# A two-layer graph kernel: longer DMA runs, more early buffers, and the weight product as three rounded products

## What was changed

- The arrays are laid out anew: a transposed or natural tile is 128 partitions by 2048 float32, so a wide unit and a natural piece is read in runs of 8 KB (2 KB before). The 16 last units now read runs of 2 KB (8 KB before). The bytes stay the same.
- Natural pieces of tiles 1 to 7 go round five places, two of them in the part of `zacc` that is not yet used; the four quarters of tile 0 have four semaphores and no wait between them. The pieces of tiles 1 to 3 are each summed half by ScalarE, half by VectorE. The first unit is loaded in two halves.
- TensorE runs 18 products of the identity before its first unit.
- The weight is rounded to hi and lo, and so is each block of `zacc` but the last; `turn` becomes three rounded products. The buffers are tiles of `y` that are no longer used.
- At the end the last unit goes in two halves, each into a bank of its own, with the product of block 6 and of the first half of block 7 between them.

```diff
-R = 512
+R = 2048
...
+NATS = [(0, 1, 0, 0, 1024), (0, 1, 0, 1024, 2048), (0, 1, 1, 0, 1024), (0, 1, 1, 1024, 2048)]
+for tile in range(1, 12):
+    NATS += [(tile, 1, 0, SUMMED_FROM[tile // TB], 2048), (tile, 1, 1, 0, 2048)]
...
+EARLY = [m for m, piece in enumerate(NATS) if 0 < piece[0] < 8]
+PLACE = [0, 0, 1, 1] + [(2 + i) % 5 for i in range(len(EARLY))]
+PLACE += [(PLACE[-1] + 1 + i) % 3 for i in range(len(NATS) - len(PLACE))]
...
+HALVED = range(FIRST, FIRST + 6)
+BY_VECTOR = [1, 3]
...
-                    src = at[j * B + half:j * B + half + T, :, u * R:(u + 1) * R].rearrange("k p r -> p k r")
+                    src = at[half * B + jt // T][:, jt % T * R:(jt % T + 1) * R]
+                    if n == 0:
+                        sp.dma_start(raw_at(n, 0, HALF), src[:, 0:HALF]).then_inc(raw_loaded[s], 16)
+                        sp.dma_start(raw_at(n, HALF, HALF), src[:, HALF:UNIT]).then_inc(raw_second, 16)
...
+            def hi_of_z(e):
+                act.wait_ge(z_ready, 2 * e + 2)
+                nc.scalar.activation(y[:, split_z(e, 0), :, :].rearrange("p c a r -> p (c a r)"),
+                                     zacc[:, e, :, :].rearrange("p c r -> p (c r)"), ACT.Copy).then_inc(zhi_ready, 1)
...
+            def lo_of_z(e):
+                dve.wait_ge(zhi_ready, e + 1)
+                nc.vector.tensor_tensor(y[:, split_z(e, 1), :, :].rearrange("p c a r -> p (c a r)"),
+                                        zacc[:, e, :, :].rearrange("p c r -> p (c r)"),
+                                        y_f[:, split_z(e, 0), :, :].rearrange("p c a r -> p (c a r)"),
+                                        ALU.subtract).then_inc(zlo_ready, 1)
...
+            def warm(count):
+
+                pe.wait_ge(ident_ready, 1)
+                for _ in range(count):
+                    nc.tensor.matmul(z[3][1][:, 0:P], ident[:, :], ident[:, :], start=True, stop=True)
...
+                        nc.tensor.matmul(product(e, t), z_hi, w_hi, start=(c == 0), stop=False)
+                        nc.tensor.matmul(product(e, t), z_hi, w_lo, start=False, stop=False)
+                        last = nc.tensor.matmul(product(e, t), z_lo, w_hi, start=False, stop=(c == CT - 1))
...
+            warm(18)
+            for n in range(LAST):
                 if n in DEGREES:
                     sum_degrees(n)
-                if n == LAST:
-                    multiply_last()
-                else:
-                    multiply(n)
-                if n >= W0 + 3 and (n - W0 - 3) % 2 == 0 and n < LAST:
-                    turn((n - W0 - 3) // 2)
-            turn(B - 2)
-            for a, b in HALVES:
-                turn(B - 1, a, b)
+                multiply(n)
+                q, odd = divmod(n - W0, 2)
+                if odd and q >= 1:
+                    turn(q - 1)
+            multiply_last(0)
+            turn(NB - 2)
+            turn_last(0)
+            multiply_last(1)
+            turn_last(1)
```

More of the change, by code:

```diff
@@ L12 @@
 BLK = T * R
-HALF = BLK // 2
 EPS = 1e-5
+RB = 512
+TB = RB // P
+NB = N // RB
+ROWBLOCKS = R // RB
+UNIT = 4 * RB
+HALF = UNIT // 2
 RAW_SLOTS = 4
@@ L20 @@
 X_SLOTS = 6
-SUMMED_FROM = [0, 1, 1, 3, 0, 0, 6, 6]
 def untransposed(k):
-    return list(range(SUMMED_FROM[k], B))
-def upper(k):
-    return sum(len(untransposed(r)) for r in range(k))
+    return list(range(B))
 def schedule():
-    return [(k, [(j * B + k, j) for j in range(B)]) for k in range(B)]
-LOWER, HIGHER = 0, T
+    return [(k, [(k * B + j, j) for j in range(B)]) for k in range(B)]
+LOWER, HIGHER = 0, 1
 PASSES = [(LOWER, range(0, 4)), (HIGHER, range(0, 8)), (LOWER, range(4, 12)), (HIGHER, range(8, 16)),
@@ L60, in subtiles @@
         half, jt = WIDE[n]
-        return [(half + i, jt) for i in range(T)]
+        return [(half * ROWBLOCKS + i, jt) for i in range(4)]
     k, g = ROWS[n - W0]
-    return [(k, g * T + i) for i in range(T)]
+    return [(k, g * TB + i) for i in range(TB)]
 def pass_of(n):
     return max(i for i in range(len(PASSES)) if OPENS[i] <= n)
-def pieces():
-    out = []
[L73 to L82, removed]
-    return out
@@ new lines, with former @@
+NATS += [(12, 4, 0, 1536, 2048)] + [(tile, 1, 1, 0, 2048) for tile in range(12, 16)]
+for tile in range(16, 24):
+    NATS += [(tile, 1, 0, 0, 2048), (tile, 1, 1, 0, 2048)]
+NATS += [(tile, 2, 1, 1024, 2048) for tile in range(24, 32, 2)]
+FIRST = 4
+SUM_COLS = 5
+EARLY = [m for m, piece in enumerate(NATS) if 0 < piece[0] < 8]
+PLACE = [0, 0, 1, 1] + [(2 + i) % 5 for i in range(len(EARLY))]
+PLACE += [(PLACE[-1] + 1 + i) % 3 for i in range(len(NATS) - len(PLACE))]
+def former(m):
+    return max([i for i in range(m) if PLACE[i] == PLACE[m]], default=None)
@@ new lines, in turn_at, with by_scalar, by_vector, columns @@
+def turn_at(m):
+    return sum(PLACE[i] == PLACE[m] for i in range(FIRST, m + 1))
+HALVED = range(FIRST, FIRST + 6)
+BY_VECTOR = [1, 3]
+def by_scalar(m):
+    return sum(i not in BY_VECTOR for i in range(m + 1))
+def by_vector(m):
+    return sum(i in BY_VECTOR or i in HALVED for i in range(m + 1))
+def columns(t):
+    out = []
+    for m, (a, count, _, _, _) in enumerate(NATS):
+        if a <= t < a + count:
+            out += [(m, 0), (m, 1)] if m in HALVED else [(m, 0)]
+    return out
@@ L101, in nats_after @@
+AFTER = {5: 2, 6: 2, 7: 2, 8: 2, 10: 2, 11: 2, 12: 2, 14: 2, 16: 2, 17: 1, 18: 1, 19: 1}
+AFTER.update({n: 1 for n in range(20, 40)})
 def nats_after(n):
-    first = 10 + sum(c for m, c in AFTER.items() if m < n)
+    first = FIRST + 6 + sum(c for m, c in AFTER.items() if m < n)
     return range(first, first + AFTER.get(n, 0))
-GROUPS = [(0, 1), (1, 2), (2, 3), (3, 4), (4, 6), (6, 7), (7, 8), (8, 10), (10, 12), (12, 16), (16, 20),
+GROUPS = [(0, 1), (1, 2), (2, 3), (3, 4), (4, 5), (5, 6), (6, 7), (7, 8), (8, 10), (10, 12), (12, 16), (16, 20),
@@ L145, in build @@
         natsum = sb("natsum", [P, N // P, SUM_COLS])
[L146 to L149, removed]
+        deg = sb("deg", [P, TB])
+        root = sb("root", [P, 2, TB])
+        inv = sb("inv", [P, TB])
+        tmp = sb("tmp", [P, TB])
         dinv = sb("dinv", [P, N // P])
[L151 to L156, removed]
+        stats = sb("stats", [P, 2, TB, 6])
+        moments = sb("moments", [P, 2, TB, 2])
+        var = sb("var", [P, 2, TB])
+        rstd = sb("rstd", [P, TB])
+        z = [[bank(f"z{s}{c}") for c in range(CT)] for s in range(ROWBLOCKS)]
         w_loaded = sem("w_loaded")
+        first_loaded = [sem(f"first_loaded{i}") for i in range(FIRST)]
         raw_loaded = [sem(f"raw_loaded{s}") for s in range(RAW_SLOTS)]
-        nat_loaded = [sem(f"nat_loaded{s}") for s in range(NAT_SLOTS)]
+        raw_second = sem("raw_second")
+        nat_loaded = [sem(f"nat_loaded{s}") for s in range(5)]
         xs_loaded = [sem(f"xs_loaded{s}") for s in range(XS_SLOTS)]
@@ L189, in build @@
         step = sem("step")
[L191 to L196, removed]
+        HALVES = [(0, TB // 2), (TB // 2, TB)]
+        DIAG = {n: [i for i, (k, jt) in enumerate(subtiles(n)) if jt // TB == k] for n in range(UNITS)}
+        DIAG = {n: places for n, places in DIAG.items() if places}
         DIAG_DONE = {n: i + 1 for i, n in enumerate(DIAG)}
+        STARTS = (0, 1)
         SUMMED = {}
@@ L202, in build @@
             for n in range(OPENS[i], OPENS[i] + len(tiles)):
[L203 to L211, removed]
+                SUMMED[n] = max(SUMMED.values(), default=0) + (i in SUMS and not (n == OPENS[i] and i in STARTS))
@@ L222, in xslot, with piece @@
+        def piece(m, a, size):
+            if PLACE[m] < NAT_SLOTS:
+                own = natx[:, PLACE[m] * UNIT:(PLACE[m] + 1) * UNIT]
+            else:
+                q = NB // 2 + 2 * (PLACE[m] - NAT_SLOTS)
+                own = zacc[:, q:q + 2, :, :].rearrange("p k c r -> p (k c r)")
+            if m < FIRST:
+                a += m % 2 * HALF
+            return own[:, a:a + size]
         def xslot(e):
             s = e % X_SLOTS
-            return natx[:, s * T * C:(s + 1) * T * C].rearrange("p (t c) -> p t c", c=C)
+            return natx[:, s * TB * C:(s + 1) * TB * C].rearrange("p (t c) -> p t c", c=C)
@@ L226, in product, with split_z, closes_done @@
         def product(e, t):
-            s = e % T if e < B - 1 else 0
+            s = e % ROWBLOCKS if e < NB - 1 else 0
             return z[s][t // 2][:, t % 2 * C:(t % 2 + 1) * C]
-        def closes_done(eng, i, k, c):
+        def split_z(e, part):
+            a = 4 * (e % ROWBLOCKS) + 2 * part
+            return slice(a, a + 2)
+        def closes_done(eng, i, s, c):
             n = CLOSES[i]
-            if k % 2 and c:
-                eng.wait_ge(halves_used, 2 * n + k // 2 + 1)
+            if s % 2 and c:
+                eng.wait_ge(halves_used, 2 * n + s // 2 + 1)
@@ L271, in load_nat @@
[L271 to L277, removed]
+                t, count, j, a, b = NATS[m]
+                before = former(m)
@@ new lines, in load_nat @@
```

(157 more changed lines are left out.)

317 lines of the change are left out of this document (141 added, 176 removed).

## What the kernel has to compute

```python
# x: 4096 x 256, adj: 4096 x 4096, weight: 256 x 256, all float32
deg  = sum(adj, axis=1)
dinv = (deg + 1.0) ** (-0.5)
aug  = dinv[:, None] * (adj + eye(4096)) * dinv[None, :]
out  = layernorm(x + relu(aug @ x @ weight))      # over the last axis, eps 1e-5
```

## The kernel as it stood

| what | value |
|---|---|
| time, median of 3 runs | 443.92 us (442.33 to 444.17) |
| the profiled execution's own time | 444.23 us |
| its span | 442.6 us |
| TensorE matmul busy | 393.8 us (89%) |
| VectorE busy | 301.7 us (68%) |
| ScalarE busy | 250.0 us (56%) |
| DMA moved | 129.55 MB, mean 293 GB/s |
| DMA packets | 56471, of them 54400 of 2 KB or more and under 8 KB |

### One profiled run, no edit

How to read it: one execution, slowest core, us unless ns; L and a number is a source line. 1 busy time by engine, 2 the same in 40 slices (tenths; PEclk the granted TensorE clock), 3 DMA queues, 4 the chain that set the end, 5 groups by cost and what they waited for, 6 DMA issues and landing times.

```text
span 442.6 us, 4895 instructions
## 1 busy us (share of the span) xinstructions
PE 393.8 (89%) x1728; PEld 323.4 (73%) x1728; DVE 301.7 (68%) x510; ACT 250.0 (56%) x331; POOL 24.1 (5%) x38
## 2 busy tenths in 40 slices
PE   0295999896999899999999999999999999999961
PEld 0174877674888687888888778888888888888940
DVE  1488757666663789778536897686457677977565
ACT  3446668597786749777877694345443443444011
POOL 0000000000000000012000112000000001120000
PEclk9999899998999989999999999999999999999987
DMA  7999699999999999999999998767854433661201
GB/s 231 389 387 387 247 368 357 387 360 390 386 340 393 386 387 386 387 387 387 386 387 391 397 392 314 241 258 245 329 194 182 152 134 119 213 192 47 96 28 67
DMA packets 56471, 129.55 MB, mean 293 GB/s; under 512 B 2432, under 2 KB 2432, under 8 KB 54400
## 3 DMA queue, kind: packets, MB, share of 16 engines
q1 hardware_dynamic: 56448, 129.25, 80.4%
HBM read 125.04 MB, written 4.19 MB: 292 GB/s over the span
## 4 chain that ended last, share of the span: by engine, by line
PE 52%; DMA 21%; DVE 13%; ACT 8%; issue 3%; SPq 1%; POOL 1%; DVEq 0%; ACTq 0%; POOLq 0%
DMA raw<-in_at 21%; PE z L706 15%; PE z L707 15%; PE z L708 15%; PE z L747 6%; DVE lo L470 4%; ACT hi L351 4%; ACT natx L367 3%; DVE colsum L487 2%; DVE zacc L546 2%; DMA natx<-in_nat 1%; ACT y L380 1%; DVE stats L576 1%; POOL raw L339 1%; SPq L277 1%
## 5 line engine op out<-in xcount | busy, mean ns | idle before, releaser
L706 PE MATMUL z<-hi,y 128*128 128x512 f32 x504 | 201.9, 401 | 33.3 <-DVE y L519 25.2
L470 DVE TENSOR_TENSOR lo<-raw,hi 128x1024 fp32r<-128x1024 f32 x128 | 154.0, 1232 | 78.1 <-ACT hi L351 78.0
L708 PE MATMUL z<-hi,y 128*128 128x512 f32 x504 | 199.1, 395 | 0.0
L707 PE MATMUL z<-lo,y 128*128 128x512 f32 x504 | 199.0, 395 | 0.0
L351 ACT ACTIVATE hi<-raw 128x1024 fp32r<-128x1024 f32 x128 | 131.7, 1054 | 98.5 <-PE z L708 74.5
L706 PEld LDWEIGHTS z<-hi,y 128*128 128x128 f32 x504 | 96.5, 191 | 58.1 <-DVE lo L470 36.6
L708 PEld LDWEIGHTS z<-hi,y 128*128 128x128 f32 x504 | 96.2, 191 | 20.6
L707 PEld LDWEIGHTS z<-lo,y 128*128 128x128 f32 x504 | 96.4, 191 | 19.8
L367 ACT ACTIVATE natx<-natx 128x2048 f32<-128x2048 f32 (+2 forms) x53 | 83.8, 1583 | 7.7 <-DMA natx<-in_nat 7.6
L339 POOL TENSOR_TENSOR raw<-raw,ident 128x128 f32<-128x128 f32 x32 | 23.4, 740 | 364.9 <-DMA raw<-in_at 364.9
L487 DVE TENSOR_TENSOR colsum<-colsum,raw 128x1024 f32<-128x1024 f32 (+2 forms) x32 | 35.8, 1117 | 0.1
(11 more groups left out here) (36 smaller groups left out, 94.5 us busy)
## 6 DMA issues: line engine op xcount, KB each, us to landing
raw<-in_at SPq DMA_DIRECT2D x64, 1024.0 KB, 10.5
natx<-in_nat SPq DMA_DIRECT2D x34, 1024.0 KB, 13.3
natx<-in_nat SPq DMA_DIRECT2D x12, 768.0 KB, 10.1
natx<-in_nat SPq DMA_DIRECT2D x8, 512.0 KB, 5.8
xs<-in_x SPq DMA_DIRECT2D x16, 256.0 KB, 7.8
natx<-in_x SPq DMA_DIRECT2D x8, 512.0 KB, 5.7
out<-natx SPq DMA_DIRECT2D x7, 512.0 KB, 3.6
out<-natx SPq DMA_DIRECT2D x2, 256.0 KB, 2.0
```

Of the source, the lines that this page charges most:

```text
L470: nc.vector.tensor_tensor(split_at(lo, n, h * HALF, HALF), raw_at(n, h * HALF, HALF), split_at(hi_f, n, h * HALF, HALF), ALU.subtract).the ...
L706: nc.tensor.matmul(z[s][c][:, :], y_hi, hi[:, a:a + R], start=opens, stop=False)
L707: nc.tensor.matmul(z[s][c][:, :], y_hi, lo[:, a:a + R], start=False, stop=False)
L708: done = nc.tensor.matmul(z[s][c][:, :], y_lo, hi[:, a:a + R], start=False, stop=closes)
```

## Timing with the edit

Faster: a run takes 4.2% less time than it did.

The kernel after takes 424.24 us (median of 4 runs, 423.31 to 425.05) beside 443.12 us for the kernel before on the same chip (4 runs, 441.16 to 444.17). The ratio is 0.9578, with a 95% interval of 0.9534 to 0.9622: 18.9 us less, or 4.2%. The profiled execution took 425.05 us, its span is 423.3 us.

The account below looks back on a forecast made before the run. TensorE was taken as the limit from about 160 us on, and before that its waits for scaled y, on bytes and buffers. 7 + 1 + 3 + 3 = 14 us gave 430 us, between 420 and 439.

Parts of the forecast that it names:

- runs of 8 KB were given no rate of their own: DMA reads of the adjacency: no row shows longer runs to be faster, so no gain was counted.
- The 7 us for places and unheld quarters: Early loads: four quarters without waits and five places start TensorE about 4 us sooner and shrink later stalls; 7 us.
- The missing bytes of the early windows: DMA below 387 GB/s: worth 4.6 us in the first 12 us, 4.6 from 44 to 66, 1.5 from 66 to 110.
- The clock term: TensorE clock of 0.92 and 0.96 costs up to 3.5 us; 1 us counted as gain, mostly from steadier work.
- The product with the weight: Three rounded products save 0.65 us of 3.45 per block, times seven 4.5 us; 3 us counted.
- its discount: Product with the weight: VectorE would rise to about 90% with rounding and subtraction, so 3 of 4.5 us counted.
- The end: Reordered end of the kernel: the first half of the last block is hidden behind matmuls; 3 us.
- The rival, VectorE holding TensorE back in the last 16 units: Last 16 units: VectorE's fixed order costs 2.5 us a pair, 18 us, time about 451 us; chance of slower 0.03.

## Afterwards

### Why the prediction was right, and where its reasons were not

The forecast was 430 us, between 420 and 439; the time is 424.24 us beside 443.12, so direction and range held. The gain was 18.9 us where 14 were summed: 7 for more places for early pieces and for a start whose four quarters of the first row sum no longer wait for each other, 1 for the clock, 3 for the product with the weight, 3 for the end. A unit below is 1 MB of the transposed adjacency and its products; there are 64, from 0 to 63.

The main cause, the largest single one, is the length of the DMA runs. Read in runs of 8 KB the same bytes came at 413 GB/s between 160 and 210 us, and at 420 between 44 and 66; in runs of 2 KB an unhindered stretch stayed at 387. The new arrays alone, put into the kernel before, gave 434.12 us beside 443.55, which is 9.4 us of the 18.9 (some natural pieces were divided differently there, three blocks and four in place of four and three). The old arrays alone, put into the kernel after, gave 431.83 us beside 424.24, 7.6 us. Up to unit 24 or so the transfers pace TensorE. An estimate with about 60 MB for that stretch: 60000/387 = 155 us at the one rate and 60000/413 = 145 us at the other, so 10 us at most, since the queue is not full all that time. The packets' own records agree, in median ns each:

```
                                      2 KB packet   4 KB packet   8 KB packet
before, 160 to 200 us                     88
before, 300 to 340 us (last units)                     159           309
after, 160 to 200 us                      84                         313
after, 300 to 340 us (last units)         84           159
```

Four packets of 2 KB take 336 to 352 ns, one of 8 KB 309 to 313, in either arrangement of the arrays. Where packets do not wait, the three times lie on a line: 75 ns for each 2 KB, and 9 ns more for each packet; packets of 4 bytes took 9 ns too. An estimate from these times, for 16 DMA engines: 16 x 2048/84 = 390 GB/s at 2 KB, 412 at 4 KB, 424 at 8 KB. So most of the gain is the run's length; what the new distance between partitions (128 KB, before 8 KB) adds or takes was not tried by itself.

The Trainium skill, page "DMA: Bandwidth & Descriptors", section Specifications, gives 512 B as the least transfer for line rate. The trace differs: at 2 KB the rate is 387 GB/s, at 8 KB 413 to 420. The Trainium skill's page "HBM Reference", section Specifications (TRN2), gives about 425 GB/s for a core that streams alone, bounded by its 16 DMA engines; the 420 GB/s here agree with that.

**The step that failed: runs of 8 KB were given no rate of their own.** The prediction said that no row showed them to be faster, and counted nothing. They are worth 5.8 to 9.2 us up to unit 47. The sign was in the trace of before, whose last 16 units were read in runs of 8 KB: the packet times above, 309 ns against four times 88. The bursts in its rate are a weaker sign. The GB/s of 40 slices from 340 to 380 us, in the view of the transfers of before:

```profile
GB/s 377 0 0 0 0 41 106 410 418 74 0 0 131 434 451 33 0 0 0 0 66 205 434 360 0 0 66 328 410 246 0 0 0 0 66 90 442 410 41 0
```

Slices of 1 us reach 410 to 451 GB/s, where the stretches read in 2 KB had 387. But in the kernel after, which reads these units in runs of 2 KB, slices of the same stretch reach 403 to 414: the peak of a burst is not yet a sustained rate.

**The 7 us for places and unheld quarters were right in part at the start, and wrong behind it.** The missing bytes of the early windows (239 and 306 GB/s where 387 were possible) were read rightly. About 4 us were forecast for TensorE's first unit, and about as much again behind it. Four kernels tell the two causes apart. Their lead over the kernel before, at the first product of unit 0 and of unit 47:

| | runs of 2 KB | runs of 8 KB |
|---|---|---|
| start as before | 0 and 0 (the kernel before) | 3.5 and 9.2 us |
| new start (quarters, halved sums, places) | 4.5 and 4.9 us | 5.1 and 10.7 us (the kernel after) |

With runs of 2 KB the new start gives 4.5 us at unit 0, as forecast, and only 0.4 more behind it. With runs of 8 KB it adds 1.5 us at unit 47. The longer runs give 5.7 and 5.2 us behind unit 0, with the old start and with the new one; ahead of unit 0 the two causes take the same wait away and do not add up. With three places in place of five, and all else as after, the kernel took 425.09 us, no difference that can be measured, and its spans were equal. A hole in the transfers is not yet a wait of TensorE: with the queue down to 361 GB/s from 44 to 66 us TensorE was busy 22.00 of 22. That the total was near is in part luck: a term of 7 us, worth 1.5 in the kernel as built, stood where a cause of 9.2 us was left out.

**The clock term, 1 us, was not seen.** It had two parts. The warm-up is worth nothing: without its 18 products the kernel took 424.09 us. They end near 8 us, the first unit begins at 14.5, and its products were 0.43 us apart with them as without. The steadier work was not tried by itself. The clock did rise to 1.00 from 44 to 110 us (0.92 and 0.96 before), but it was 0.84 from 33 to 44 us, where it had been 1.00, and its mean from 12 to 160 us is 0.97 in both kernels, where that of the kernel before leaves out its slow first unit, of which there is no record. The page "TensorE: Matmul & The Clock Gate" of the Trainium skill, Part 1, gives 1.2 GHz for an array that has stood idle and 2.4 GHz for a busy one; the trace agrees, with 0.43 and 0.23 us for 512 columns.

**The product with the weight was right in mechanism, with its discount wrong.** Six float32 products of 3.45 us became shorter by 3.2 us together, 0.53 each; the prediction had 0.65. It then took off a third for VectorE, whose load rose to 35.49 of 40 us, the 90% that was forecast, and TensorE still never waited (40.00 of 40). With the product in float32 the kernel took 428.73 us. So the term is 3.7 us by the products' own time, 7 x 0.53, and 4.5 us by the run, not 3.

**The end was under-sized.** It was put at 3 us, for the half unit that hides the wait. With the old order alone put back the kernel took 428.84 us, so it is 4.6 us by the medians, 3.7 when each kernel is set against the kernel before on its own chip, and 4.9 in the traces (33.6 beside 28.7 us from the first product of unit 62 to the end). The part left out was the clock: in the old order TensorE stands idle for 4.4 us, the granted clock falls to 0.50, and the product of the first half of block 7 takes 3.79 us there and 1.73 in the new order, 2.1 us of the difference. The trace of before had shown it at the same place:

```profile
427.94 3.44 PE z L747 x8
```

The rival, VectorE holding TensorE back in the last 16 units, did not come about: from 300 to 406 us the trace has no wait of TensorE.

Undoing runs, weight product and end one at a time costs 7.6 + 4.5 + 4.6 = 16.7 of the 18.9 us. The 2.2 left are within the spread of the medians. The new start (the quarters, the halved sums, the order of the early pieces) was not undone by itself; the table above gives it 1.5 us.

### What to carry to other kernels

Where a kernel is bound by bytes, lay the arrays out so that a descriptor's run in HBM is several KB (here 4 KB would give about two thirds of the gain, by the estimate from packet times). A stretch with the queue always full tells the rate for its length alone; the time of a longer packet elsewhere in the same trace can already show another. Before giving more buffers to a queue with holes in it, look whether the consumer was idle in them. When two changes remove the same wait, run all four combinations: each alone can look worth most of the sum. At the end of a kernel put independent matmuls between dependent ones: it takes the wait away and keeps the clock up.

### What was not expected of the hardware

- A sustained load on one core moved 387 GB/s in runs of 2 KB and 413 to 420 in runs of 8 KB, 7 to 9% more, with half as many packets.
- A DMA packet took 84 ns at 2 KB, 159 at 4 KB and 309 at 8 KB: 75 ns for each 2 KB and 9 ns for the packet itself.
- The products of the first unit began 0.43 us apart in the kernels with and without the warm-up. The 18 identity products, which the trace records as 36 matmuls, had kept TensorE busy for 6.6 us before a pause of 6.4 us; the granted clock fell to 0.50 at 13.2 us, in that pause, and came back at 20.0. In the trace without the warm-up the first record of the clock is at 18.9 us. Ahead of it the view says 1.00 although the products are 0.43 us apart, so for the first products their distance has to be read.
- A block of 512 rows times the 256 x 256 weight took 3.45 us as float32 and, from the milestones, about 2.9 us as three rounded products, although there are 24 matmuls in place of 8. Each of the 24 took 0.12 us; the trace records each float32 one as two, 3.45 us for 16.
